# A causal mask added by VectorE in PSUM, attention's second half from the 41st dense tile, and Q's weights requested inside the convolution

**Profiler page.** How to read it: one execution, slowest core, us unless ns; L and a number is a source line. 1 busy time by engine, 2 the same in 40 slices (tenths; PEclk the granted TensorE clock), 3 DMA queues, 4 the chain that set the end, 5 groups by cost and what they waited for, 6 DMA issues and landing times.

```text
span 1513.8 us, 20093 instructions; the slowest of 8 cores (1499.9 to 1513.8 us)
## 1 busy us (share of the span) xinstructions
PE 1460.9 (97%) x7200; PEld 667.8 (44%) x7200; DVE 759.5 (50%) x1289; ACT 277.3 (18%) x735; POOL 143.1 (9%) x255
## 2 busy tenths in 40 slices
PE   5899999999999999999999899999999999999996
PEld 2344444444444444444444444545444444444442
DVE  5777666666666676666153796752111211211144
ACT  2222000000000000000365574422000100100034
POOL 1011111111111111113000000010000000000000
PEclk9999999999999999999999999999999999999998
DMA  8886776777766767777977343882625526427359
GB/s 206 213 214 129 114 115 110 114 115 115 115 114 112 116 115 115 113 115 119 166 128 133 110 164 97 211 174 55 117 38 97 93 50 109 80 46 125 56 153 292
DMA packets 64784, 188.18 MB, mean 124 GB/s; under 512 B 6704, under 2 KB 6832, under 8 KB 64688
## 3 DMA queue, kind: packets, MB, share of 16 engines
q0 software_dynamic: 42416, 130.04, 52.4%
q1 hardware_dynamic: 22272, 56.86, 11.7%
HBM read 300.12 MB, written 16.78 MB: 209 GB/s over the span
## 4 chain that ended last, share of the span: by engine, by line
PE 84%; DMA 10%; DVE 2%; issue 1%; SPq 1%; ACT 1%; POOL 0%; ACTq 0%; DVEq 0%; POOLq 0%
PE psB L313 19%; PE psA L313 18%; PE psB L478 15%; PE psA L478 15%; PE psA L437 6%; DMA xs<-xT 4%; DMA wvb<-wv 3%; PE psA L406 2%; PE psA L417 2%; PE psA L427 2%; PE psB L458 2%; PE psB L284 2%; DMA wraw<-cw 2%; DMA bias_a<-projb 1%; SPq L951 1%
## 5 line engine op out<-in xcount | busy, mean ns | idle before, releaser
L478 PE MATMUL psA<-wfs,x1ta 128*128 128x512 bf16 x1024 | 228.2, 379 | 0.0
L478 PE MATMUL psB<-wfs,x1tb 128*128 128x512 bf16 x1024 | 226.2, 379 | 0.0
L677 DVE TENSOR_TENSOR w<-wraw 128x512 f32<-128x512 bf16 x176 | 121.4, 690 | 188.4 <-DMA wraw<-cw 186.5
L313 PE MATMUL psA<-xt,wraw 128*128 128x512 bf16 x704 | 213.0, 379 | 2.0 <-DVE wab L681 2.0
L313 PE MATMUL psB<-xt,wraw 128*128 128x512 bf16 x704 | 211.3, 379 | 0.0
L313 PE MATMUL psB<-xt,wab 128*128 128x512 bf16 x704 | 209.4, 379 | 0.0
L313 PE MATMUL psA<-xt,wab 128*128 128x512 bf16 x704 | 209.4, 379 | 0.0
L892 POOL DMA_DIRECT2D wraw<-cw x192 | 102.0, 531 | 607.3 <-PE psA L313 260.0
L478 PEld LDWEIGHTS psB<-wfs,x1tb 128*128 128x128 bf16 x1024 | 100.2, 98 | 120.9
L478 PEld LDWEIGHTS psA<-wfs,x1ta 128*128 128x128 bf16 x1024 | 99.6, 98 | 117.2
L680 DVE TENSOR_TENSOR wab<-w,wraw 128x512 bf16<-128x512 f32 x176 | 121.8, 692 | 19.3 <-DVE w L677 1.4
(11 more groups left out here) (105 smaller groups left out, 1091.2 us busy)
## 6 DMA issues: line engine op xcount, KB each, us to landing
wraw<-cw POOLq DMA_DIRECT2D x192, 384.0 KB, 5.7
wfs<-Wp POOLq DMA_DIRECT2D x32, 1024.0 KB, 8.9
xs<-xT SPq DMA_DIRECT2D x32, 513.0 KB, 19.2
xst<-xn SPq DMA_DIRECT2D x16, 1024.0 KB, 5.8
out<-stg SPq DMA_DIRECT2D x32, 512.0 KB, 6.7
pjw<-projw POOLq DMA_DIRECT2D x8, 1024.0 KB, 50.5
wqb<-wq POOLq DMA_DIRECT2D x4, 512.0 KB, 13.5
wkb<-wk POOLq DMA_DIRECT2D x2, 1024.0 KB, 28.0
```

Of the source, the lines that this page charges most:

```text
L313: mm = e.matmul(pbank((oc % 2) * 4 + comp), w, xt_ap(dc, comp), start=(dc == 0), stop=(dc == DC - 1))
L478: mm = e.matmul(pbank(half * 4 + t), x1t_tile(half, dc, t), wfs[n % NWS][:, i * 512:(i + 1) * 512], start=(dc == 0), stop=False)
L677: e.tensor_add(w02[:, :], raw[:, 0:n], raw[:, 2 * n:3 * n]).then_inc(sem["w02_v"], 1)
```

**Timings so far.**

- time, median of 3 runs: 1517.95 us (1516.84 to 1521.91)
- the profiled execution's own time: 1515.36 us
- its span, slowest core (core 6): 1513.8 us; cores 1499.9 to 1513.8
- granted TensorE clock of the cores: 0.994 to 0.996
- TensorE busy (PE): 1460.9 us, 97%
- VectorE busy (DVE): 759.5 us, 50%
- ScalarE busy (ACT): 277.3 us, 18%
- chain of waits: TensorE 84%, DMA 10%, VectorE 2%

**Task.**

```python
# x: (4, 2048, 4096); attention over blocks of 128 tokens, 16 heads of 64
y = conv1d(x, conv_w, width 3, 'SAME') + conv_b        # 4096 -> 3 * 1024
q, k, v = split(y, 3)
qh, kh, vh = q @ wq + bq, k @ wk + bk, v @ wv + bv
scores = (qh / 8) @ kh.T                               # per block and head
scores = where(causal, scores, -1e9)
p = softmax(scores)
o = (p @ vh) @ wo + bo
x = layernorm(x + o @ proj_w + proj_b)                 # 1024 -> 4096
x = layernorm(x + x @ W.T + b + lora(x))               # 4096 -> 4096
```

**Patch.** The mask becomes a 128x128 tile in float32, which VectorE adds to all eight heads' scores in PSUM before it takes their maximum; the two matmuls that wrote the mask ahead of each unit's scores go. The first unit of the second half moves from dense tile 50 to 41, and the seven others with it. Three of the four loads of Q's weights are issued between the last weight pieces of the convolution.

```diff
-G_SLOT1 = 50
+G_SLOT1 = 41
...
+def bcast_mid(ap2d, reps):
+    return dataclasses.replace(ap2d, ap=[ap2d.ap[0], [0, reps], ap2d.ap[1]])
...
-    mask4 = sb("mask4_s", OFF_MASK4, (128, 512), BF16)
+    mask4 = sb("mask4_s", OFF_MASK4, (128, 128), F32)
...
-            for k in range(2):
-                e.matmul(pbank(4 + k), idb[:, :], mask4[:, :], start=True,
-                         stop=False, skip_group_check=True)
             for i in range(8):
...
                     kh_ap(half, h // 2)[r:r + 64, t * 128:t * 128 + 128],
-                    start=False, stop=True, skip_group_check=True)
+                    start=True, stop=True)
...
             e.wait_ge(sem["sc_t"], u + 1)
-            e.reduce_max(negmax[:, c0:c0 + 8],
-                         ps_s.rearrange("p (h k) -> p h k", h=8), axis=AX.X,
-                         negate=True).then_inc(sem["max_v"], 1)
+            s3 = ps_s.rearrange("p (h k) -> p h k", h=8)
+            e.tensor_add(s3, s3, bcast_mid(mask4[:, :], 8)
+                         ).then_inc(sem["mk_v"], 1)
+            e.wait_ge(sem["mk_v"], u + 1)
+            e.reduce_max(negmax[:, c0:c0 + 8], s3, axis=AX.X, negate=True).then_inc(sem["max_v"], 1)
...
             e.dma_start(out=wraw[p % NSLOT][:, :], in_=cw[oc, g, :, :]
                         ).then_inc(wraw_ld[p % NSLOT], 16)
-        e.wait_ge(sem["piece_t"], NPC - 7)
-        for q in range(4):
-            wq_load(q)
+            if p >= NPC - 3:
+                wq_load(p - NPC + 3)
+        wq_load(3)
         half_load(wkb, wk, 0, "wk0_ld")
```

More of the change, by code:

```diff
@@ L123, in build_nc @@
     bv_d = dt("bv", (128, WC))
-    mask_d = dt("mask4", (128, 512), BF16)
+    mask_d = dt("mask4", (128, 128))
     idb_d = dt("idb", (128, 128), BF16)
@@ L230, in build_nc @@
         "conv_v", "qk_t", "qk_a", "vt_t", "vt_v", "wo_t", "wo_a", "pj_t",
-        "px_v", "pj_v", "sc_t", "max_v", "exp_a", "rcp_v", "pn_v", "tp_t",
+        "px_v", "pj_v", "sc_t", "max_v", "mk_v", "exp_a", "rcp_v", "pn_v", "tp_t",
         "pte_v", "o_t", "oev_a", "sq1_a", "ln_v", "var_v", "lnv_a", "rs_a",
@@ L1050, in stage_inputs @@
         "bv": np.ascontiguousarray(arr("attn_bv").reshape(WC, 128).T),
-        "mask4": np.ascontiguousarray(np.tile(
-            np.triu(np.full((128, 128), -1e9, f32), 1), (1, 4)).astype(BF16N)),
+        "mask4": np.triu(np.full((128, 128), -1e9, f32), 1),
         "idb": np.eye(128, dtype=BF16N),
```

**After the run.** Change in run time: +0.95%.

The changed kernel takes 1533.01 us (median of 6 runs) against 1517.35 us for the kernel before (median of 6, measured beside it). The ratio is 1.0095, with a 95% interval of 1.008 to 1.0111, which is about 14.4 us slower.

A forecast was written before the change was run, and what follows sets the result against it. The prediction took TensorE, 97% busy, to bound the kernel. It summed waits growing by about 17 us against 9 us saved to 1526 us, in a range of 1515 to 1534 us.

The forecast's parts named there:

- The loop: Attention: VectorE's loop with the mask add becomes 7.25 us a unit, TensorE's falls to 6.5, so TensorE is held to 7.25.
- Waits in the first half, some 5 us: First half of attention: TensorE, held to VectorE's loop of 7.25 us, waits some 5 us in all.
- The first output projection tile, 6 us: First output projection tile: ScalarE puts a second-half unit's exponentials ahead of the awaited evacuation, 6 us of wait against 1.4 before.
- Beside the projection, 8.8 us a unit and some 8 us more of waits: Projection's start: the 4.0 us wait stays; three units need VectorE about 8.8 us each against TensorE's 6.5, some 8 us more.
- The clock, 1 to 2 us: After the long waits: the granted clock is 0.91 of full for 20 us, which may cost 1 to 2 us more.
- Savings of 9 us: Attention: removed mask matmuls give 6.9 us, Q's earlier weight request at most frees a 2.2 us wait; about 9 at best.
- the sign: Whole kernel: slower, at 1526 us, with a chance of 0.65 for slower by over 0.3%.
- the mechanism: Attention: VectorE's mask add lengthens a loop beyond TensorE's turn, and waits grow by more than the 9 us saved.

The follow-up runs named there:

- the first reordering: Against the changed kernel: VectorE takes the next unit's mask and maximum ahead of a unit's normalization, transposes one tile later; 1532.56 us, ratio 1.0115 to the kernel before.

**Why the prediction was right, and where its terms were off.**

The main cause: the mask add on VectorE. With it alone (second half at tile 50, Q's weights as before) the kernel took 1527.43 us, 10.5 of the 14.4 us by which the change is slower. In the first half the add makes VectorE's loop last 7.15 us a unit, longer than the 6.52 us that TensorE needs; beside the projection, where VectorE is full, it makes a unit 8.75 us long instead of 7.41. The start at tile 41 alone cost 4.0 us and the early weight requests alone 1.8 us, the latter within its uncertainty; the three add up to 16.3.

- **The loop.** The prediction put the mask add at 1.23 us plus 0.1 us, and the loop of VectorE (mask, maximum, exponentials, normalization of a unit, which is 8 heads of 128 tokens) at 7.25 us against 6.5 us for TensorE. Measured: 1.23 us and 0.10 us, a loop of 7.15 us, and 6.52 us for TensorE in a run without any mask. That in the first half the loop was the cost, and not the work, is shown by reordering: with the next mask and maximum ahead of the normalization and the transposes two tiles later, units came every 6.63 us and the kernel was 8.2 us faster than the changed one. Of this, 6.5 us lie between the first Q tile and the first output projection tile. Beside the projection units stayed 8.75 us apart in either order: there VectorE is full, and the work itself is the cost.
- **Waits in the first half, some 5 us.** The profile after has 5.8 us on the slowest core, in seven waits.
- **The first output projection tile, 6 us.** 5.6 us, behind the exponentials of a second-half unit, as forecast. With the earlier start alone it was 3.1.
- **Beside the projection, 8.8 us a unit and some 8 us more of waits.** The unit's time was right, 8.75 us with the mask alone, and the wait at the projection's start, forecast to stay at 4.0 us, took 4.4. The growth was not right: between 853 and 905 us TensorE waits 7.0 us in the changed kernel, where it waited 4.8 in the corresponding stretch before (842 to 905 us), 2.2 us more. The forecast charged each of the three units there with the full difference of 8.8 to 6.5. But VectorE had spaced the units there 7.41 us apart already, so a unit grew by 1.34 us; why the waits grew by still less than three times that is not shown.
- **The clock, 1 to 2 us.** Too small. After the 5.6 us wait 16 matmuls took 6.10 us, where 16 take 3.57 at the full clock: 2.5 us for one wait. Another such stretch follows the wait of 4.4 us; the granted clock was 0.83 over 20 us both times, against 0.91 before. From the first Q tile to the first tile behind the projection TensorE is busy 3.6 us less, where 6.9 us of matmuls went (means over the six cores whose traces hold every matmul); the other 3.3 us are the price of the clock, granted at 0.975 there against 0.992.
- **Savings of 9 us.** This is the step that failed. The request for Q's weights "can at most free the weight wait of 2.2 us", said the forecast, and it set no cost against that; the request can also delay. Alone it shortened the stretch behind the first Q tile by 2.1 us, but that tile started 2.4 us later: the convolution's last weight piece, now behind two of Q's loads on the same queue, took 10.60 us to land on the slowest core, 7.8 to 11.8 on the eight, against 4.8 to 7.3 before. The 6.9 us of matmuls were counted in full, which goes with counting the waits from TensorE's shortened 6.5 us a unit. Taken by itself their removal is worth less: with the mask left out altogether the kernel gained 2.6 us, since beside the projection units stay 7.41 us apart on VectorE even without the matmuls.

The forecast's own terms add up to 17.6 us without the clock and about 19 with it, where its sum has 17. Measured, between the first Q tile and the first tile behind the projection (the same six cores), TensorE is idle 12.8 us more, 6.9 us of matmuls are gone and the others take 3.3 us longer: 9.2 us, where the forecast had 8 for the whole kernel. The convolution's end came 4.0 us later in the mean of all cores (2.4 to 2.6 in the three other runs with early requests), and the forecast had no loss there. So the sign and the mechanism held, and so did the range, though 1533 us is only 1 us inside its upper end. The size of 8 us was short of 14.4, and it came that near partly by luck: the waits beside the projection, some 6 us too large, made up for the clock and the convolution's end.

**What to carry to other kernels.**

An operation moved from a full engine to one that is 50% busy is free only if that engine's work isn't a link in a loop with the full engine: add up the loop step by step, from one start to the next of the same instruction, and compare it with the full engine's own time per turn. Idle time in that loop is all that can be added to it without cost: 1.03 us here, of which 0.6 were left once the change had taken 0.43 us from TensorE's turn, and 1.33 us were added. Do this for each stretch by itself: beside the projection VectorE had no idle time at all, and a unit grew from 7.41 to 8.75 us. And when order is to be changed to shorten a loop, follow the moved step to its consumers as well: the first reordering here only swapped a loop of 7.15 us for another of 7.49 us.

**What the runs showed of the hardware that was not expected.**

The clock's price per wait was larger than expected. TensorE has two levels, 1.2 and 2.4 GHz; a granted clock of 0.83 over 20 us is a mean of both. In the chain of waits of the changed kernel stand sixteen matmuls with no wait ahead of them (L418), the evacuation by ScalarE that ends at 828.97 us, and the matmuls that waited for it (L428):

```profile
809.70 3.57 PE psA L418 x16
...
827.93 1.04 ACT ot L566 x4
828.97 0.14 issue
829.10 6.10 PE psA L428 x16
835.20 0.35 PE psB L340 x8
```

Sixteen matmuls took 6.10 us after TensorE had stood still for 5.6 us; sixteen of the same shape took 3.57 us. The wait cost 8.1 us rather than 5.6.
